# A decoder layer: the first batch begins with one head group, and GpSimd's softmax sums are made per head

## The diff under test

Four things are done together. Each batch takes its slot numbers from one of three tables (first, middle, last batch), all of them different from the one before. Batch 0 projects head group 0 of all token tiles first (`lead`), transposes and stacks it, and then does the other three groups; the last tile's projection moves in among the first units. The small tables for the masks are loaded on ScalarE's queue and made early, and ScalarE issues the loads of the feed-forward weights. GpSimd's sums are 512 columns, one head, each with its own signal, and what waits for them waits by head.

```diff
-LEAD = {SA: 22, CA: 30}
-LATE = 3
-SUM_FIRST = {SA: (10, 8, 8, 8), CA: (8, 8, 9, 7)}
-KEYS_AT = (7, 15, 25, 33)
-HOLD, HOLD_AT = 19, -4
-SUMS = {SA: "nppp", CA: "pppp"}
+PLACES = {
+    "SUMS": {SA: "npnp", CA: "pppp"},
+    "SUM_FIRST": {SA: (12, 8, 7, 8), CA: (8, 9, 9, 8)},
...
+FIRST = dict(PLACES, **{
+    "SUMS": {SA: "ppnp", CA: "pppp"},
+    "LATE": 0,
+    "KEYS_AT": (4, 15, 25, 33),
...
+LAST = dict(PLACES, **{
+    "SUMS": {SA: "nppp", CA: "pppp"},
...
+TO_HALF = (9, 15, 23, 31, 39, 47, 55, 63, 71, 79, 87, 95)
+HOLD, HOLD_AT = 20, -7
...
+def places(b):
+    return FIRST if b == 0 else LAST if b == B - 1 else PLACES
...
+    at = min(slots)
+    for k in range(KD):
+        put(at + k // 2, OTHER, ("proj", 0, T - 1, k))
+    put(at + 2, OTHER, ("proj_add", 0, T - 1), ("proj_t", 0, T - 2), ("proj_lo", 0, T - 2))
+    put(at + 3, OTHER, ("proj_t", 0, T - 1), ("proj_lo", 0, T - 1), ("stack_proj", 0, 1))
+    for g in (2, 3):
+        put(sa_slot(0, STACK_AT[g - 2]), AFTER, ("stack_proj", 0, g))
+
+    put(sa_slot(0, TO_HALF[0] - 6), OTHER, ("load_weights", 0))
     for c in range(MH):
-        put(sa_slot(0, 3 + 7 * c), OTHER, ("weights", c))
-        put(sa_slot(0, 9 + 7 * c), OTHER, ("to_half", c))
+        if c + 1 < MH:
+            put(sa_slot(0, TO_HALF[c]), OTHER, ("load_weights", c + 1))
+        put(sa_slot(0, TO_HALF[c]), OTHER, ("to_half", c))
...
+    first += [("weight_v",), ("tables",), ("scale", 1, 0, 0), ("scale", 1, 0, 1), ("norm", 1, 0, 0), ("scale", 1, 0, 2),
+              ("norm", 1, 0, 1), ("norm_lo", 1, 0, 0), ("scale", 1, 0, 3), ("lead", 0), ("norm", 1, 0, 2),
+              ("norm_lo", 1, 0, 1), ("lead", 1), ("norm", 1, 0, 3), ("norm_lo", 1, 0, 2), ("norm_lo", 1, 0, 3),
+              ("lead", 2), ("lead", 3), ("weight_o",), ("lead_add",), ("lead_t",), ("lead_lo",), ("stack_proj", 0, 0),
+              ("weight_o_lo",)]
...
+                elif kind == "lead":
+
+                    t = step[1]
+                    if t == 0:
+                        claim(("lead",))
+                        pe.wait_ge(w_lo, 1)
+                    wait_released(pe, ("norm", 1, 0, t))
+                    for k in range(KD):
+                        for n, (a, c) in enumerate(((0, 0), (0, 1), (1, 0))):
+                            last = nc.tensor.matmul(bank_of(("lead",))[:, P * t:P * (t + 1)],
+                                                    actT[:, a, k, P * t:P * (t + 1)], wv[:, c, k, 0:P],
+                                                    start=k == 0 and n == 0, stop=k == KD - 1 and n == 2)
...
-                    if kt == 0 and j % 2 == 0:
-                        need(act, sums, 4 * (u - 1) + j // 2 + 1)
+                    if kt == 0:
+                        need(act, sums, 2 * HG * (u - 1) + j + 1)
...
-                    pool.wait_ge(exp_done, UNITS * u + HG + j + 2)
-                    nc.gpsimd.tensor_tensor(acc[:, j:j + 2], probs[:, 0, j:j + 2], probs[:, 1, j:j + 2],
+                    pool.wait_ge(exp_done, UNITS * u + HG + j + 1)
+                    nc.gpsimd.tensor_tensor(acc[:, j], probs[:, 0, j], probs[:, 1, j],
                                             ALU.add).then_inc(sums, 1)
```

More of the change, by code:

```diff
@@ L67 @@
-SUM_LAST = {SA: (19, 16, 17, 15), CA: (16, 16, 15, 19)}
-LOAD_X = 25
-ADD_BO = (27, 30, 31, 35)
-KEYS_AT = (7, 15, 25, 33)
[L72 to L80, removed]
+PLACES = {
+    "SUMS": {SA: "npnp", CA: "pppp"},
+    "LEAD": {SA: 22, CA: 30},
+    "LATE": 3,
+    "LAG": 2,
+    "DENOM": {SA: (23, 24, 24, 22), CA: (22, 23, 24, 24)},
+    "DIVIDE": (24, 29, 26, 23),
+    "DIVIDE_STEP": (1, 0, 0, 1),
+    "FOLD": (30, 33, 27, 28),
+    "OUT_AT": (33, 35, 31, 31),
+    "OUT_ADD": (37, 40, 36, 33),
+    "STATS2": (39, 40, 37, 35),
+    "SCALE2": (41, 41, 38, 38),
+    "NORM2": (45, 42, 41, 40),
+    "BACK": (29, 30, 28, 28),
+    "EVAC": (17, 18, 20, 19),
+    "SUM_FIRST": {SA: (12, 8, 7, 8), CA: (8, 9, 9, 8)},
+    "THIRD": {SA: (15, 14, 12, 10), CA: (10, 12, 13, 11)},
+    "SUM_LAST": {SA: (19, 16, 18, 15), CA: (16, 16, 15, 21)},
+    "LOAD_X": 24,
+    "ADD_BO": (25, 29, 31, 35),
+    "KEYS_AT": (7, 15, 25, 33),
+    "STATS1": (48, 50, 52, 53),
+    "RSTD1": 55,
+    "SCALE1": (60, 62, 65, 65),
+    "PROJ_AT": (13, 17, 21, 25),
+    "NORM1": (4, 5, 12, 14),
+    "STATS3": (80, 80, 82, 84),
+    "SCALE3": (83, 84, 86, 87),
+    "NORM3": (86, 86, 88, 88),
+}
@@ new lines @@
+FIRST = dict(PLACES, **{
+    "SUMS": {SA: "ppnp", CA: "pppp"},
+    "LATE": 0,
+    "DENOM": {SA: (23, 23, 24, 21), CA: (22, 21, 22, 24)},
+    "DIVIDE": (25, 27, 26, 24),
+    "DIVIDE_STEP": (2, 0, 0, 1),
+    "FOLD": (32, 31, 27, 28),
+    "OUT_AT": (34, 33, 31, 31),
+    "OUT_ADD": (38, 39, 36, 33),
+    "STATS2": (39, 40, 38, 34),
+    "SCALE2": (41, 42, 43, 37),
+    "NORM2": (47, 43, 45, 39),
+    "BACK": (27, 30, 26, 27),
+    "EVAC": (17, 17, 22, 19),
+    "SUM_FIRST": {SA: (10, 8, 8, 9), CA: (8, 9, 8, 7)},
+    "THIRD": {SA: (13, 14, 11, 11), CA: (10, 12, 12, 11)},
+    "SUM_LAST": {SA: (19, 16, 18, 15), CA: (16, 18, 15, 19)},
+    "LOAD_X": 22,
+    "ADD_BO": (27, 30, 30, 34),
+    "KEYS_AT": (4, 15, 25, 33),
+    "STATS1": (44, 45, 46, 49),
+    "RSTD1": 51,
+    "SCALE1": (58, 59, 63, 66),
+    "PROJ_AT": (13, 17, 21, 31),
+    "NORM1": (5, 6, 11, 15),
+    "STATS3": (80, 80, 82, 85),
+    "SCALE3": (82, 86, 86, 88),
+    "NORM3": (85, 88, 88, 89),
+})
@@ new lines @@
+LAST = dict(PLACES, **{
+    "SUMS": {SA: "nppp", CA: "pppp"},
+    "DENOM": {SA: (24, 24, 24, 22), CA: (24, 23, 24, 25)},
+    "DIVIDE": (24, 28, 26, 23),
+    "FOLD": (30, 31, 26, 28),
+    "OUT_AT": (33, 34, 30, 31),
+    "OUT_ADD": (37, 39, 36, 33),
+    "STATS2": (39, 39, 37, 35),
+    "SCALE2": (41, 41, 38, 39),
+    "BACK": (31, 30, 28, 28),
+    "SUM_FIRST": {SA: (10, 8, 8, 8), CA: (8, 9, 9, 7)},
+    "THIRD": {SA: (15, 14, 13, 10), CA: (10, 12, 13, 11)},
+    "SUM_LAST": {SA: (19, 16, 17, 15), CA: (16, 16, 15, 19)},
+    "ADD_BO": (26, 30, 31, 37),
+    "KEYS_AT": (7, 15, 25, 31),
+    "STATS1": (47, 54, 55, 55),
+    "RSTD1": 57,
+    "SCALE1": (60, 63, 66, 67),
+    "NORM1": (4, 6, 11, 17),
+    "STATS3": (80, 80, 81, 84),
+    "SCALE3": (82, 85, 86, 86),
+    "NORM3": (86, 88, 88, 88),
+})
@@ L116, in ca_slot, with max_slot, out_slot @@
     return PERIOD * b + PHASE + MID + n
-def max_slot(b, x, i):
+def max_slot(p, b, x, i):
     if x == SA:
[L122 to L129, removed]
+        return sa_slot(b, i - p["LEAD"][SA])
+    return ca_slot(b, i - p["LEAD"][CA] - (p["LATE"] if i < p["LEAD"][CA] else 0))
+def out_slot(p, g, k):
+    return p["OUT_AT"][g] + (k if g < 2 else k // 2)
 WEIGHT = {"maxima": 50, "probs": 50, "values": 210, "denom": 210, "proj": 150, "out_proj": 150, "norm": 100,
@@ L169, in layout @@
     for b in range(B):
+        p = places(b)
         for x in (SA, CA):
@@ L182, in layout @@
                 for kt in range(T):
[L183 to L189, removed]
@@ L190, in layout @@
-                put(at + DENOM[x][g], AFTER, ("denom", b, x, g))
+                    put(at + HG * (kt | 1) + HG - 1 + p["LAG"], AFTER, ("values", b, x, g, kt))
+                put(at + p["EVAC"][g], AFTER, ("evacuate", b, x, g))
+                put(at + p["SUM_FIRST"][x][g], OTHER, *(("sum_first", b, x, g, j) for j in range(HG)))
+                if p["SUMS"][x][g] == "p":
+                    for j in range(HG):
+                        put(at + p["THIRD"][x][g] + j // 2 * 2, OTHER, ("sum_third", b, x, g, j))
@@ L191, in layout @@
+                put(at + p["SUM_LAST"][x][g], OTHER, *(("sum_last", b, x, g, j) for j in range(HG)))
+                put(at + p["DENOM"][x][g], AFTER, ("denom", b, x, g))
                 if x == SA:
                     for q in range(T):
-                        put(at + DIVIDE[g] + DIVIDE_STEP[g] * q, OTHER, ("divide", b, g, q))
-                    put(at + FOLD[g], OTHER, ("fold", b, g))
-                    put(at + FOLD[g] + 1, OTHER, ("fold_lo", b, g))
+                        put(at + p["DIVIDE"][g] + p["DIVIDE_STEP"][g] * q, OTHER, ("divide", b, g, q))
+                    put(at + p["FOLD"][g], OTHER, ("fold", b, g))
+                    put(at + p["FOLD"][g] + 1, OTHER, ("fold_lo", b, g))
@@ new lines, in layout @@
+                    put(at + p["OUT_ADD"][g], OTHER, ("out_add", b, g))
+                    put(at + p["STATS2"][g], OTHER, ("stats", 2, b, g), ("rstd", 2, b, (g,)))
+                    put(at + p["SCALE2"][g], OTHER, ("scale", 2, b, g))
+                    put(at + p["NORM2"][g], OTHER, ("norm", 2, b, g))
+                    put(at + p["NORM2"][g] + 1, OTHER, ("norm_lo", 2, b, g))
+                else:
+                    put(at + p["DENOM"][x][g] + 1, AFTER, ("den_copy", b, x, g))
+                    put(at + p["BACK"][g], OTHER, ("back_d", b, g))
+                    put(at + p["BACK"][g] + 1, OTHER, ("back_r", b, g), ("back_o", b, g))
+                    put(at + p["BACK"][g] + 2, OTHER, ("back_add", b, g))
@@ L216, in layout @@
         for g in range(G):
```

(131 more changed lines are left out.)

101 lines of the change are left out of this document (31 added, 70 removed).

## What the kernel has to compute

```python
def reference(x, ctx, lens, Wv, bv, Wo, bo, b_key, wg, wu, wd):   # x (8, 512, 512)
    h = layernorm(x);  p = split_heads(h @ Wv.T + bv)              # 16 heads of 32
    x = x + merge(softmax(p @ p.T / sqrt(32)) @ p) @ Wo.T + bo
    k, v = split(ctx)                                              # (8, 512, 512) each
    logits = split_heads(layernorm(x)) * 32**-0.5 @ k.T + b_key - 1e12 * (position >= lens)
    x = x + merge(softmax(logits) @ v)
    h = layernorm(x)
    return x + (silu(h @ wg.T / 127) * (h @ wu.T / 127)) @ wd.T / 127   # hidden 1536
```

## Where the time went without the edit

| what | value |
|---|---|
| time, median of 3 (lowest to highest) | 1746.39 us (1745.24 to 1749.97) |
| the profiled execution: time, span | 1746.59 us, 1744.8 us |
| busy: TensorE matmuls | 1624.6 us (93%) |
| busy: VectorE | 1205.2 us (69%) |
| busy: ScalarE | 989.2 us (57%) |
| busy: GpSimd | 1149.6 us (66%) |
| mean granted TensorE clock | 0.974 of full speed |

### One profiled run, no edit

How to read it: one execution, slowest core, us unless ns; L and a number is a source line. 1 busy time by engine, 2 the same in 40 slices (tenths; PEclk the granted TensorE clock), 3 DMA queues, 4 the chain that set the end, 5 groups by cost and what they waited for, 6 DMA issues and landing times.

```text
span 1744.8 us, 34369 instructions
## 1 busy us (share of the span) xinstructions
PE 1624.6 (93%) x13184; PEld 874.8 (50%) x13184; DVE 1205.2 (69%) x2203; ACT 989.2 (57%) x1903; POOL 1149.6 (66%) x810
## 2 busy tenths in 40 slices
PE   4876999999999999999999999999999999999899
PEld 2232435564465545654465644655456544654366
DVE  4766658685777768686687767776686857777142
ACT  2573667546663567636674566735676356745532
POOL 0482589647893598917896478935989278955931
PEclk9786999999999999999999999999999999999899
DMA  6633062103412034111421034120441123210000
GB/s 167 164 125 99 10 119 63 48 22 55 123 36 52 9 73 124 46 31 29 106 78 45 17 55 125 33 59 1 80 117 46 32 37 74 72 45 16 1 13 25
DMA packets 109397, 107.84 MB, mean 62 GB/s; under 512 B 38297, under 2 KB 87833, under 8 KB 108209
## 3 DMA queue, kind: packets, MB, share of 16 engines
q1 hardware_dynamic: 105458, 103.80, 24.1%
q10 hardware_dynamic: 3776, 1.84, 0.8%
HBM read 46.58 MB, written 8.41 MB: 32 GB/s over the span
## 4 chain that ended last, share of the span: by engine, by line
PE 74%; DVE 11%; issue 4%; ACT 4%; POOL 3%; DMA 2%; SPq 1%; ACTq 0%; DVEq 0%; POOLq 0%
PE work L835 17%; PE score_a L742 11%; PE score_b L758 10%; PE work L853 7%; PE attn L770 6%; PE attn L776 6%; DVE negmax L1089 5%; PE work L818 5%; PE work L713 4%; PE work L790 4%; DVE work L1104 2%; ACT probs L942 2%; PE work L701 2%; POOL acc L1218 1%; DVE actT L1065 1%
## 5 line engine op out<-in xcount | busy, mean ns | idle before, releaser
L1089 DVE TENSOR_REDUCE negmax<-score_a 128x1 f32<-128x512 f32 x1024 | 674.6, 683 | 275.4 <-PE score_a L742 271.2
L942 ACT ACTIVATE probs<-score_b 128x512 f32<-128x512 f32 x1024 | 585.2, 597 | 321.7 <-PE score_b L758 299.8
L742 PE MATMUL score_a<-k_stack,q_stack 99*128 99x512 f16 (+1 forms) x1024 | 397.3, 396 | 56.0 <-DVE negmax L1089 37.0
L758 PE MATMUL score_b<-q_stack,k_stack 100*128 100x512 f16 (+1 forms) x1024 | 392.0, 387 | 26.3 <-ACT probs L942 22.7
L1201 POOL TENSOR_TENSOR acc<-probs 128x1024 f32<-128x1024 f32 x128 | 300.0, 2366 | 118.1 <-PE work L790 96.5
L1241 POOL TENSOR_TENSOR hid<-hraw,hid 128x256 f16<-128x256 f32 x192 | 129.1, 673 | 207.0 <-ACT hid L988 207.0
L1225 POOL TENSOR_TENSOR acc<-acc,probs 128x1024 f32<-128x1024 f32 x112 | 263.2, 2363 | 0.0
L1218 POOL TENSOR_TENSOR acc<-acc,probs 128x1024 f32<-128x1024 f32 x112 | 261.8, 2360 | 0.0
L742 PEld LDWEIGHTS score_a<-k_stack,q_stack 99*128 99x128 f16 (+1 forms) x1024 | 100.1, 98 | 261.9 <-DVE negmax L1089 145.6
L835 PE MATMUL work<-x3T,wg 128*128 128x256 f16 x1536 | 200.2, 273 | 4.3 <-DVE actT L1065 4.3
L835 PE MATMUL work<-x3T,wu 128*128 128x256 f16 x1536 | 200.0, 273 | 0.0
(11 more groups left out here) (83 smaller groups left out, 1699.7 us busy)
## 6 DMA issues: line engine op xcount, KB each, us to landing
k_stack<-pqT SPq DMA_DIRECT2D x192, 128.0 KB
q_stack<-pqT SPq DMA_DIRECT2D x84, 128.0 KB
xin<-in_x SPq DMA_DIRECT2D x32, 256.0 KB, 7.6
res<-in_x SPq DMA_DIRECT2D x8, 1024.0 KB, 5.2
v_ctx<-in_ctx SPq DMA_DIRECT2D x8, 1024.0 KB, 6.2
keyT<-in_ctx_kT SPq DMA_DIRECT2D x32, 256.0 KB, 3.2
out<-res SPq DMA_DIRECT2D x32, 256.0 KB, 2.3
q_stack<-actT SPq DMA_DIRECT2D x96, 64.0 KB
```

The costliest lines, as they stand in the source:

```text
L742: nc.tensor.matmul(score_a[:, n % 2, :], q_stack[0:K_MAX[x_], g, j, P * t:P * (t + 1)], k_stack[0:K_MAX[x_], g, j, :], start=True, stop=Tr ...
L758: nc.tensor.matmul(score_b[:, n % 2, :], k_stack[0:rows, g, j, P * kt:P * (kt + 1)], q_stack[0:rows, g, j, :], start=True, stop=True).then ...
L942: nc.scalar.activation(probs[:, kt, j, :], score_b[:, n % 2, :], ACT.Exp, scale=(1.0 / (SP_ * SP_ * DH ** 0.5), 1.0 / CA_SCORE)[x_]).then_ ...
L1089: nc.vector.tensor_reduce(negmax[:, g % 2, T * j + t:T * j + t + 1], score_a[:, n % 2, :], AX_X, ALU.max, negate=True).then_inc(max_done, 1)
```

## Timing with the edit

The edit cost 0.68% of the run time.

The changed kernel takes 1757.36 us (median of 5 runs, 1756.30 to 1757.72) against 1745.71 us before, measured beside it: ratio 1.0068, 95% interval 1.0056 to 1.0081. It is slower by 0.7%, where a gain was forecast. (One correction to the text ahead of the prediction: a batch has 64 units of self-attention and 64 of cross-attention, not 128 of each.)

What follows compares the result with a forecast made beforehand. TensorE was taken to bound the middle (busy 193.67 of 200 us), a chain of latencies the start. Gains of 7 + 5 + 5 + 5 + 2 = 24 us gave 1722 us, range 1706 to 1739 us.

Steps and rivals of the forecast that it cites:

- Nothing from GpSimd's own time.: Middle of the run: with TensorE setting the time, halving GpSimd's 2366 ns additions was expected to change nothing through GpSimd's own time.
- About 2 us from the finer signals.: Middle: ScalarE's exponentials wait 4.7 us for the per-head sums; signalling in halves of an addition should gain about 2 us.
- The start, 22 us in four terms.: First batch: TensorE has slack and a chain of latencies sets its end; gains of 7, 5, 5 and 5 us.
- the first stack copy: Start: copies land at 40.6 us; projecting, transposing and stacking head group 0 first should bring this forward about 7 us.
- TensorE was busy 3.4 us more from 120 to 150 us: Stretch where TensorE was busy 18.64 of 30 us: placements made for the first batch alone might return 5 us.
- ScalarE's waits for weight loads: At 101.81 us a 6.46 us weight load is on the chain; issuing it early from ScalarE should remove about 5 us.
- The fourth: Key scaling at 63.65 us, key load behind the tables: loading tables early on ScalarE's queue removes about 5 of 6.4 us.
- The path to slower.: New placements grow the middle's idle 6.3 us in 200 by over half (25 us or more), ending near 1755 us; slower 0.05.

## Review

### Why the prediction was wrong

The main cause of the slowdown is GpSimd's additions of one head. With the sums of the changed kernel made two heads at a time again, and one n group (a head group for which GpSimd makes two additions a head instead of three, and TensorE sums two tile sets) in the middle batches as before, it took 1741.77 us: 15.6 us less than the changed kernel and 0.16% less than the kernel before. Of these, putting back the n group alone gave 2.3 us (1755.10 us), which is near the noise; from there, joining the heads gave 13.3 us, with ScalarE and TensorE still waiting head by head. The kernel before with the per-head additions alone took 1755.17 us, 9.2 us more than without them.

These additions turned the sign, but they are not the larger part of the miss. From the forecast of 1722 us to the measured 1757.36 are 35 us: 26 at the start (22 forecast as a gain, 3.9 measured as a loss), 7.6 in the middle, 2 of the finer signals. Even with the sums put back the kernel lies 20 us above the forecast. So two steps failed: GpSimd's own time was put at nothing, and the start's gains were added up.

- **"Nothing from GpSimd's own time."** This step made the change a loss. The prediction spoke of halves of a 2366 ns addition and gave no reason why the halves should cost no more than the whole; half an addition takes 1273 ns, and back to back a set of four heads takes 4.93 us instead of 4.65. With 1.232 us for 512 columns and 2.327 us for 1024, an instruction costs about 0.14 us (2 times 1.232 less 2.327) beside its columns. GpSimd's busy time rose by 50.5 us with the per-head additions alone, 0.14 us for each of the 368 additions that were cut in two. GpSimd is busy 66% of the span, but at the end of self-attention it has almost no pause: its in-order list held up the inverse deviation of the last token tile, and TensorE waited 1.6 us for that tile instead of 0.8 in each of four batches. With the heads joined in that one group, the wait was 0.8 us again. In the changed kernel with one n group the same lateness shows as TensorE's wait for the sums: 5.6 us in four batches per head, 1.1 us in pairs. "GPSIMD Engine Reference" of the Trainium skill, section "Elementwise — side-by-side cycle accounting", gives 4497 ns for an addition of 2048 columns and names two software hops in the dispatch of every instruction; an estimate from the two sizes of this case, 0.14 plus 4 times 1.09, is 4.5 us, so the trace agrees with that time. What the 0.14 us consist of, no run here shows.
- **"About 2 us from the finer signals."** Not found. ScalarE's waits for the sums had been 4.7 us and are 5.0 us, and TensorE waits for all eight signals of a group before its denominator, so a signal per head gives that wait nothing.
- **The sums' n groups.** The prediction didn't cost them, though the diff has them: a second n group in the six middle batches. In the kernel before, this alone took 1751.85 us, 0.85 us of TensorE time a batch. In the changed kernel it is also a relief for GpSimd, and putting it back alone gave only 2.3 us, near the noise.
- **The start, 22 us in four terms.** This is the larger part of the miss. Three terms were there, smaller: the first stack copy landed 4.6 us earlier (7 forecast), TensorE was busy 3.4 us more from 120 to 150 us (5 forecast; its granted clock was 0.82 there, for 0.86), and ScalarE's waits for weight loads from 40 to 150 us fell from 7.6 to 3.3 us (5 forecast). The fourth was misread: the 6.4 us ahead of the key scaling were no wait for a load, as ScalarE made eight exponentials in them; the keys were scaled 3.7 us earlier because they stand behind five exponentials now. And adding the terms up was wrong. The first exponential came 2.0 us earlier; then the second head group's shift row took 7.5 us on the queue that now carries the weights, for 3.1; and cross-attention of the first batch began at 174.9 us in both kernels. It then took 75.7 us for 71.8, so the second batch began 3.9 us later. With the next batch's last projection six slots earlier, 1.5 us of this came back; with the sums put back, 1.3 us. The two were not tried together, and the cause of the rest stays open.
- **The path to slower.** The prediction named new placements that cost the middle 25 us or more, and 1755 us as the outcome; against a gain of 24 us that makes about 1747 us, and 1755 would take a loss of some 33. That the measured 1757.36 us lie near is luck. The middle did lose, 7.6 us, but by the sums: with them put back, a middle batch takes 201.78 us for 202.44 with the new placements, and the last batch 281.2 us for 283.5.

### What to carry to other kernels

Before an instruction is cut in two, take its cost from two sizes in the same trace: here 512-column additions stood in the profile (1277 ns) beside 1024-column ones (2366 ns), and would have told it. An engine that is busy two thirds of the span can be full for 20 us where it matters; look at its timeline there, and at what small in-order work stands behind the larger one. Gains along a chain at the beginning are worth what is left of them where the next limit takes over, so follow them to the end of the stage before adding them up.

### What the runs showed of the hardware

GpSimd's addition of float32 tiles has a cost of about 0.14 us an instruction, worked out from 1.232 us (512 columns) and 2.327 us (1024 columns) back to back. A 4 KB copy on a queue that also carried stack copies of 128 KB and a weight load of 768 KB took 7.50 us, and 3.11 us in the kernel whose weight loads were on the other queue; the loads were not moved alone. Middle batches of one execution differ by about 1 us (202.5 and 203.4 us), though they go through the same steps; what makes the difference was not tried.
